# Weight blocks on column halves of the array, and the last experts in the order up, up, down, down

**Profile.** How to read it: one execution, slowest core, us unless ns; L and a number is a source line. 1 busy time by engine, 2 the same in 40 slices (tenths; PEclk the granted TensorE clock), 3 DMA queues, 4 the chain that set the end, 5 groups by cost and what they waited for, 6 DMA issues and landing times.

```text
span 231.0 us, 3689 instructions; the slowest of 8 cores (228.4 to 231.0 us)
## 1 busy us (share of the span) xinstructions
PE 218.6 (95%) x1473; PEld 191.8 (83%) x1473; DVE 102.8 (44%) x268; ACT 89.6 (39%) x217; POOL 18.2 (8%) x22
## 2 busy tenths in 40 slices
PE   6699998988999999999989999998999999999994
PEld 6696786865898989999788998887889898999883
DVE  3439997885514057857564433664270100000000
ACT  3016896432332652002311626765257222331230
POOL 6000045081000000000500000000000000000000
PEclk9999899989999999999997998999999999898999
DMA  6999999651203694445960186300044479879100
GB/s 119 314 323 335 278 364 335 224 194 78 92 0 91 250 294 143 182 182 189 323 218 3 61 302 220 146 3 0 9 176 182 139 247 356 278 265 294 64 3 20
DMA packets 7297, 42.12 MB, mean 182 GB/s; under 512 B 936, under 2 KB 1536, under 8 KB 2928
## 3 DMA queue, kind: packets, MB, share of 16 engines
q1 hardware_dynamic: 6992, 41.41, 53.2%
q10 hardware_dynamic: 288, 0.48, 0.7%
HBM read 41.77 MB, written 0.11 MB: 181 GB/s over the span
## 4 chain that ended last, share of the span: by engine, by line
PE 77%; DVE 13%; DMA 3%; ACT 2%; POOL 2%; issue 1%; SPq 0%; DVEq 0%
PE bank L172 69%; DMA ring<-w_qk 3%; PE bank L1048 2%; DVE kz L514 2%; PE bank L795 2%; POOL prob L225 2%; DVE xn L455 1%; DVE prob L526 1%; DVE cT L507 1%; DVE split_lo L483 1%; PE bank L767 1%; DVE mx L525 1%; PE bank L175 1%; DVE xn L456 1%; PE bank L174 1%
## 5 line engine op out<-in xcount | busy, mean ns | idle before, releaser
L172 PEld LDWEIGHTS bank<-xT,ring 128*128 128x128 f32 x592 | 72.8, 203 | 3.7 <-DMA ring<-w_qk 2.0
L172 PE MATMUL bank<-xT,ring 128*128 128x112 f32 x592 | 73.6, 287 | 2.1 <-DMA ring<-w_qk 1.7
L172 PE MATMUL bank<-ring,hT 128*112 128x256 f32 x196 | 45.5, 385 | 0.0
L172 PEld LDWEIGHTS bank<-ring,hT 128*112 128x112 f32 x196 | 34.3, 180 | 6.9
L433 ACT ACTIVATE hT<-bank,cb_sb 128x112 f32<-128x112 f32 x64 | 17.2, 361 | 31.7 <-PE bank L172 31.7
L753 DVE SCALAR_TENSOR_TENSOR X<-bank,share,X 112x256 f32<-112x256 f32 x8 | 3.9, 484 | 51.3 <-PE bank L172 51.3
L795 PE MATMUL bank<-ident 128*128 128x128 f32 x92 | 14.4, 319 | 1.6 <-POOL ident L216 1.6
L795 PEld LDWEIGHTS bank<-ident 128*128 128x128 f32 x92 | 13.6, 229 | 1.8 <-POOL ident L216 1.6
L697 DVE CUSTOM_DVE_ANT_0 p<-bank,mask_sb 112x375 f32<-112x375 f32 x16 | 8.7, 546 | 8.1 <-PE bank L172 7.8
L172 PE MATMUL bank<-ring,oT 128*112 128x256 f32 x48 | 11.1, 381 | 0.0
L174 PE MATMUL bank<-split_hi,cTs_hi 128*125 128x512 f32 x24 | 10.7, 446 | 0.2 <-DVE split_lo L483 0.2
(11 more groups left out here) (193 smaller groups left out, 280.6 us busy)
## 6 DMA issues: line engine op xcount, KB each, us to landing
ring<-w_e SPq DMA_DIRECT2D x16, 1024.0 KB, 6.1
ring<-w_gu SPq DMA_DIRECT2D x4, 1024.0 KB, 5.9
ring<-w_f SPq DMA_DIRECT2D x3, 1024.0 KB, 6.3
ring<-w_wq SPq DMA_DIRECT2D x2, 1024.0 KB, 11.8
ring<-w_w SPq DMA_DIRECT2D x2, 1024.0 KB, 16.7
ring<-w_dn SPq DMA_DIRECT2D x4, 512.0 KB, 4.0
ring<-w_qk SPq DMA_DIRECT2D x2, 512.0 KB, 8.3
ring<-w_qk SPq DMA_DIRECT2D x1, 1024.0 KB, 11.7
```

Source lines behind the costliest of these rows:

```text
L172: return nc.tensor.matmul(o, left, right, start=start, stop=stop)
```

**Starting point.**

| | before |
|---|---|
| median of 3 runs | 235.36 us |
| profiled execution, time | 232.91 us |
| its span, slowest of 8 cores | 231.0 us (228.4 to 231.0) |
| PE busy | 218.6 us (95%), 1473 matmuls |
| PE weight loads busy | 191.8 us (83%) |
| VectorE, ScalarE busy | 102.8 us, 89.6 us |
| granted TensorE clock, mean of that core | 0.971 |
| HBM read | 41.77 MB, 181 GB/s over the span |

**Reference program.**

```python
qkv = x @ W_qkv + b_qkv                                  # layer 0 attention: q and k
h = gelu(xn @ w1 + b1); x = x + h @ w2 + b2              # layer 0 cross attention's MLP, 256 -> 1024 -> 256
g = einsum('nh,ehm->enm', x, w_gate); u = einsum('nh,ehm->enm', x, w_up)   # layer 0: 16 experts of 128, and 2 shared
inter = silu(g) * u; y_e = einsum('enm,emh->enh', inter, w_down)
q = xn @ Wq; h = xn @ W1; val, gate = split(h, 2); ... + (silu(gate) * val) @ W2   # layer 1 cross attention
# layer 1: 8 experts, 256 -> 1024 -> 256, all computed for every token
h = gelu(einsum('bsd,edf->bsef', x, W1) + b1)
all_out = einsum('bsef,efd->bsed', h, W2) + b2
out = sum(take(all_out, top2 of the gates) * softmax(top2 weights))
```

**Modification.** Every weight block of `by_features` is multiplied as two products of 64 weight columns each: output features 0 to 63 of the block go to PSUM partitions 0 to 63, the others to 64 to 127, with the same moving tokens. The loop over the experts of the last stage goes in steps of two: down e, down e+1, up e+2, up e+3.

```diff
@@ by_features
                     for k in range(KT):
                         if first is not None:
                             half_kept(first, k)
-                        ins = mm(ps[bank][:, col:col + T], w(name, a + k * step, P), xT[:, k, :], k == 0, k == KT - 1)
+                        for half in range(2):
+                            ins = mm(ps[bank][half * DH:(half + 1) * DH, col:col + T], w(name, a + k * step + half * DH, DH), xT[:, k, :], k == 0, k == KT - 1)
                     return ins
@@ the last stage
-                for e in range(E1):
+                for e in range(0, E1, 2):
                     f_down(e)
                     if e == 0:
                         pe.wait_ge(s("f_shareT"), 1)
                         mm(ps[0][0:T, 0:D], shareT[:, :], eb2[:, :], True, True).then_inc(s("f_bias"), 1)
+                    f_down(e + 1)
                     if e + 2 < E1:
                         f_up(e + 2)
+                        f_up(e + 3)
```

**Effect.** The kernel now needs 1.5% less time.

The kernel with the change takes 231.76 us, the median of 4 runs (231.35 to 231.94), against 235.19 us before (4 runs, 234.73 to 235.79): 3.4 us less, a ratio of 0.9851 with a 95% interval of 0.9818 to 0.9885. Here and in the experiments some executions were slower because the cores of one die ran at a lower clock; the medians hold them, the ratios leave them out.

What follows compares the result with a forecast made beforehand. TensorE was taken as the bound, busy 95% of the span. 5.9 us saved less 2.6 us for stretches gave 3.3 us, or 4.6 us with a free way in; about 4 us less was expected: 231.4 us, range 228.0 to 235.4.

Steps and rivals of the forecast that it cites:

- What bounds the stages: Where the change acts: TensorE bounds the kernel, busy 95% of the span; no wait on another engine in the expert stages.
- The pace of the halves: All 592 instructions of the weight blocks: 50 ns a half, 101 ns a pair against 111 ns, saving 5.9 us.
- The fixed cost of a stretch of halves: Each way into halves and return to whole products: 0.2 us for both, 0.09 us of it the return.
- four stretches instead of seven: Last experts: the new order leaves fewer stretches of halves, about 13 in the kernel; 2.6 us lost instead of 3.2 us.
- The start gains nothing: First 64 instructions: their gain is mostly lost, since the weights arrive late there.
- the way to the slower side: Clock at full load: if denser halves double its falls, the time ends at about 237.5 us; slower given 0.10.
- My 3.3 to 4.6 us: Whole kernel: 5.9 us saved less 2.6 us lost gives 3.3 us; 4.6 us if the way into halves is free.

**Why the prediction was right in its time and short in its terms.**

**The main cause.** A block of 128 weight columns times 112 tokens, split into two products of 64 columns for the two column halves of the array, takes less time, because the two halves run side by side. In the trace a float32 product is two instructions, and the times here are for one of them: whole ones start every 111 ns, and in the last experts a pair of halves takes 98 ns on average over a block of 128 (two halves start 6 or 7 ns apart, the next two 96 ns later, and the rest is spent at the ends of the block). With the halves alone, in the old order of the experts, the kernel took 228.15 us against 232.21 us (ratio 0.9816); with the new order alone 231.73 us (ratio 0.9996). With the same halves sorted so that 16 instructions in a row use one half of the array, the last experts took 69.73 us instead of 54.37 us (one execution, the same on all eight cores): the halves pay only when they alternate, and the smaller weight loads alone do not. Nor is it that the two halves share their moving tokens: the kernel's older halves, in the second cross attention, have different moving sides and start in the same pairs, 7 and 89 ns apart.

**The forecast** was 231.4 us, about 4 us less, in the range 228.0 to 235.4; 231.76 us was measured, 3.4 us less, on what is called the first chip here; the experiments ran on what is taken to be another, the second chip. The direction and the mechanism held: halves side by side are quicker, each stretch of them has a fixed cost, and fewer stretches keep more of the gain. What bounds the stages was read rightly too: TensorE waits for no other engine in the last experts, before or after, and it stays 95% busy. But that 231.4 and 231.76 us lie so close is in part luck: the gain at full clock was put too low, and the clock then took part of it, for which the sum had no term.

Times of the stages at full clock on the second chip, from the start of one block to the start of the next:

| stretch | before | whole change | less |
|---|---|---|---|
| up of the first MLP (layer 0) | 3.56 us | 3.21 us | 0.35 us |
| its down, to the first mixture of experts | 6.48 us | 6.65 us | -0.17 us |
| first mixture of experts | 23.88 us | 22.88 us | 1.00 us |
| second cross attention, first product to its first down | 11.53 us | 10.45 us | 1.08 us |
| the rest of it | 30.31 us | 30.47 us | -0.16 us |
| last experts | 57.27 us | 54.37 us | 2.90 us |
| sum | | | 5.00 us |

The spans agree: on that chip the cores whose mean granted clock was 1.00 took 227.05 us before (median of 12) and 221.9 us with the whole change (median of 15), 5.1 us less.

- **The pace of the halves was mis-sized.** I took 50 ns a half, 101 ns a pair and so 10 ns saved an instruction, from a burst of 24 instructions in the second cross attention. In the changed kernel 128 halves took 6.29 us and 64 took 3.21 us: the 64 in between come at 48 ns, 96 ns a pair, which saves about 15 ns an instruction. The burst agrees: at 48 ns its 24 take 1.15 us, and 0.15 us of its 1.30 us is a fixed part, where I had taken 0.09 us.
- **The fixed cost of a stretch of halves was too low as well.** I put it at 0.2 us, 0.09 us of it within the stretch. Within a stretch it is about 0.15 us, and the block behind it pays more: from the start of a down to the start of the up behind it, it was 3.64 us with the halves in the old order and 3.45 us with whole products, 0.19 us for each stretch. Together that is about 0.34 us. The Trainium skill says in TensorEngine Tiling (Array Packing), section Key Properties, that a change of tiling mode drains TensorE; the trace agrees that a change costs time, 0.19 us in the block behind the halves.
- **The two together.** For the last experts the terms of the forecast give 256 x 10 ns - 4 x 0.2 us = 1.8 us, and 2.9 us was measured. The ups alone save 13.5 ns per whole instruction, with the fixed part within them counted in: (0.93 + 3 x 0.84) / 256, with 0.93 us for the first two ups (7.21 to 6.28) and 0.84 us for each later two (2 x 3.56 to 6.28). For the whole kernel the sum was 3.3 us and the measured gain at full clock 5.0 us.
- **Why the new order is there.** Without halves it is worth nothing (57.30 against 57.27 us). With them it leaves four stretches of halves instead of seven: the last experts take 55.19 us in the old order and 54.37 us in the new one, 0.8 us. I had said four stretches instead of seven and priced it at 0.6 us; that step held in kind and was a little low.
- **The start gains nothing, as forecast.** Between the first product of layer 0's attention and those of the context the cores took 16.1 to 18.8 us before and 17.2 to 18.2 us with the change, on the same chip.
- **The clock was named as the way to the slower side, and it took a part on the first chip.** The forecast said that the time would end at about 237.5 us if the denser halves doubled the falls of the clock. In the profile of after a core spent 44 to 51 us at a granted clock of 0.81, against 25 to 33 us before, about half as much again; in the last experts alone it was 15 to 24 us against 0 to 10 us, and that stage took 56.93 to 58.51 us instead of 54.37, where before it had taken 57.27 to 58.98. So of its 2.9 us only 0.2 to 1.2 us were left there. The slowest core of after, at 230.1 us, entered the last experts 4.3 to 5.4 us later than the other cores of its die; ahead of them it had a granted clock of 0.57 over 4 us and 0.53 over 7 us where another core of its die had 1.00. On the second chip, where the mean granted clock was 0.98 and more with and without the change, the same kernel gave a ratio of 0.9749 (0.9680 to 0.9818) against 0.9851 (0.9818 to 0.9885) on the first. That the denser products caused the lower clock on the first chip is not shown: the clock of before is known there from one execution, which was quicker than all its timed ones, and on the second chip the clock didn't fall with the change.

The sum should have been 5.0 us less at full clock, and less than that on a chip that lowers the clock: 3.4 us was measured there. The 1.6 us between the two is a remainder put down to the clock and was not measured by itself. My 3.3 to 4.6 us was too small in the first and had no term for the second.

**What to carry to other kernels.**

Where weight blocks of 128 columns meet a short moving side (112 tokens here), TensorE seems to go by the weight load, 111 ns an instruction in float32 here. Splitting the block into two products on the column halves, alternating between the halves from product to product, brought a pair to 98 ns. Keep such stretches long: each stretch of halves makes the whole products behind it 0.19 us longer, more than half of what one up of 64 halves gains (0.35 us), so an order that puts two ups in a row doubles the net gain of an expert (0.15 us in the old order, 0.32 us in the new).

**What the runs showed of the hardware.**

- Whole products with few moving columns seem to go by their weight load. The timeline of the kernel before, core 6, has products with 16 moving columns on 112 weight columns:

```profile
119.39 3.23 PE L172 MATMUL bank<-qsq,prob 112*112 112x16 f32 x32
122.47 2.58 PE L795 MATMUL bank<-ident 128*128 128x128 f32 x14
```

They start every (122.47 - 119.39) / 32 = 96 ns; 112 moving tokens on 128 weight columns start every 111 ns. Seven times the moving columns and 16 more weight columns together cost 15 ns. The Trainium skill gives a weight load in TensorE: Matmul & The Clock Gate, section LDWEIGHTS (loading the stationary operand), as its columns divided by 1.2 ns, which is 93 and 107 ns; the trace agrees within 4%, with 96 and 111 ns. By that rule, as an estimate, two loads of 64 columns one after the other would take the same 107 ns; a pair of halves was measured at 98 ns, so the loads of the two halves seem to overlap too.
- On one column half, instructions with 64 weight and 112 moving columns start 96 ns apart; on both halves, a pair of them starts every 96 ns. The second half of the array comes free. In the sorted sequence the average was 79 ns, since the other half starts when three of the 16 instructions of this one are still to start.
- On the first chip the granted clock went to 0.81 with TensorE busy all the time; on the second this stage ran at 1.00 on all cores of the profiled executions of before and of the whole change. The Trainium skill describes in TensorE: Matmul & The Clock Gate, section Seeing it yourself, a peak-current limiter that takes a whole die to 13/16 of the clock once a third core of it runs dense matmuls, and holds it there while the load lasts. The trace agrees with the figure (0.81) and with the die: all four cores of the first die (0 to 3) had one stretch of 15.1 us in the last experts, as the windows of core 3 show beside those of core 1 above. It doesn't agree that the limit lasts as long as the load: the clock was back at 1.00 after 15.1 us with TensorE still busy, and on the second chip the profiles of before and of the whole change have no stretch at 0.81 with the same load on all eight cores.

```profile
core 3: us, PE busy (x), PEclk, DMA share, GB/s
180.00:185.00 5.00, 5.00 (x110) 1.00 0.99 279
185.00:190.00 5.00, 5.00 (x26) 0.81 0.79 269
190.00:195.00 5.00, 5.00 (x34) 0.81 0.82 285
195.00:200.00 5.00, 5.00 (x92) 0.81 0.94 311
200.00:205.00 5.00, 5.00 (x46) 1.00 0.81 244
```
